# Feed-forward stages in units of two tiles, with another way to round to the four-bit grid

## The edit

A feed-forward stage goes through units of two tiles. Each step of h is one instruction for both tiles (704 elements a partition where it was 352). PSUM is one tensor of eight banks: gate uses banks 0 and 1, up 2 and 3, the transposes of h 4 and 5, the down product 6, all without alternation from unit to unit; the transposes of the input now write bank 0. The rounding has two steps instead of four: ScalarE writes the magnitude times 2^22 as bf16, and VectorE adds and subtracts the larger of it and a constant in one instruction each. The inverse scale of h is multiplied in by VectorE where it was GpSimd; for the input it stays on GpSimd. The statistics of the next batch stand at the end of the batch's second unit, and the first quantisation steps of that batch stand at the start of the unit that follows.

```diff
-        bank = [psum(f"bank{i}", [P, 512]) for i in range(8)]
+        banks = psum("bank", [P, 8, 512])
+        bank = [banks[:, i, :] for i in range(8)]
...
+        def grid_steps(y, val, mag, q, mx, nsc, nud, inv):
...
+            return [
+                lambda: nc.vector.tensor_reduce(mx[:, 0:blocks], yb, AX, ALU.max, apply_absolute_value=True),
+                lambda: nc.vector.tensor_scalar(nsc[:, 0:blocks], mx[:, 0:blocks], -1.0 / 6.0, -1e-12, ALU.mult, ALU.min),
+                lambda: nc.vector.tensor_scalar(nud[:, 0:blocks], mx[:, 0:blocks], NUDGE / 6.0, NUDGE * 1e-12, ALU.mult, ALU.max),
+                lambda: nc.vector.reciprocal(inv[:, 0:blocks], nud[:, 0:blocks]),
+                lambda: (nc.vector if len(q.shape) == 3 else nc.gpsimd).tensor_tensor(vb, yb, over(inv), ALU.mult),
+                lambda: nc.scalar.activation(mag, val, ACT.Abs, scale=2.0 ** 22),
+                lambda: nc.vector.scalar_tensor_tensor(val, mag, MAGIC, val, ALU.max, ALU.add),
+                lambda: nc.vector.scalar_tensor_tensor(val, mag, MAGIC, val, ALU.max, ALU.subtract),
+                lambda: nc.gpsimd.tensor_tensor(q_out, q_in, q_over, ALU.mult),
+            ]
...
         def ffn_vector(dve, name):
...
             def body(T, first, last):
...
-                    if not last and t == TPB - 2:
-                        ln_stats(dve, s, T, n + 1, F_LINKS)
...
+                for u in range(JF + 3 if last else JF):
+                    n, t = u // UPB + 1, u % UPB
...
                     if follows and t == 0:
+                        x_step(T, n, 0)
+                        x_step(T, n, 1)
                         x_step(T, n, 2)
+                        x_step(T, n, 3)
                     if follows and t == 1:
+                        x_step(T, n, 6)
+                    if u < JF:
+                        product(T, u, first, last)
+                    if follows and t == 1:
+                        x_step(T, n, 7)
+                    if u < JF:
+                        h_step(T, u, 1, first)
+                    if active(u - 1, JF, first, last):
+                        h_step(T, u - 1, 7, first)
+                    if u < JF:
+                        h_step(T, u, 2, first)
+                        h_step(T, u, 3, first)
+                        h_step(T, u, 4, first)
+                    if active(u - 1, JF, first, last):
+                        h_step(T, u - 1, 8, first)
+                    if u < JF:
+                        h_step(T, u, 5, first)
+                    if active(u - 3, JF, first, last):
+                        add_out(T, u - 3)
+                    if not last and t == UPB - 1:
+                        ln_stats(dve, s, T, n + 1, F_LINKS)
...
         def ffn_gpsimd(pool, name):
...
+                    if follows and t == 0:
                         x_part(T, n, 4)
                     if follows and t == 1:
+                        x_part(T, n, 8)
+                    if active(u - 1, JF, first, last):
+                        h_part(T, u - 1, 9, first)
+                    if not last and t == UPB - 1:
+                        ln_rstd(pool, s, T, n + 1, shifted=True)
...
         def ffn_scalar(act, name):
...
+                    if u < JF:
+                        silu(T, u, first)
+                    if active(u - 1, JF, first, last):
+                        magnitude_h(T, u - 1, first)
+                    if follows and t == 0:
+                        magnitude_x(T, n)
+                    if active(u - 2, JF, first, last):
+                        copy_h(T, u - 2, first)
+                    if follows and t == UPB - 1:
                         copy_x(T, n)
+                    if not last and t == UPB - 1:
                         ln_norm_scalar(act, s, T, n + 1)
...
         def ffn_tensor(pe, name):
...
+                    if u < JF:
+                        gate_up(T, u, first)
+                    if active(u - 2, JF, first, last):
+                        transpose_h(T, u - 2)
+                    if follows and t == UPB - 1:
+                        transpose_x(T, n, T.at(JF, u + 1))
+                    if active(u - 3, JF, first, last):
+                        down(T, u - 3)
```

More of the change, by code:

```diff
@@ L99, in macaron_kernel @@
         at = 0
[L100 to L105, removed]
+        UW = 2
+        f_x, f_xv = carve(S), carve(S)
+        f_xa = carve(S // 2).bitcast(BF16)
+        at_attn1 = at
+        f_sg = [carve(UW * F) for _ in range(2)]
+        f_h = [carve(UW * F) for _ in range(2)]
+        f_v = [carve(UW * F) for _ in range(2)]
+        f_q = [carve(UW * FT * P).rearrange("p (w k) -> p w k", w=UW) for _ in range(2)]
         f_xT = [carve(S), sb("f_xT1", [P, S])[:, :]]
-        f_qT = [carve(FT * P).rearrange("p (c t) -> p c t", c=FT) for _ in range(2)]
+        f_qT = [carve(UW * FT * P).rearrange("p (w c t) -> p w c t", w=UW, c=FT) for _ in range(2)]
+        f_a = carve(UW * F // 2).bitcast(BF16)
+        at = at_attn1
         a_q = [carve(S) for _ in range(2)]
@@ L246, in quant_steps @@
                 lambda: pool.tensor_tensor(qb, vb, over(sc), ALU.mult),
+            ]
+        XSTEPS = 9
+        X_ACT = 5
+        NUDGE = 1.0 + 2.0 ** -21
+        def grid_steps(y, val, mag, q, mx, nsc, nud, inv):
+            width = 1
+            for n in y.shape[1:]:
+                width *= n
+            blocks = width // BLK
+            yb, vb = (t.rearrange("p (b k) -> p b k", k=BLK) for t in (y, val))
+            over = lambda t: t[:, 0:blocks].rearrange("p (b a) -> p b a", a=1).broadcast_to([P, blocks, BLK])
+            if len(q.shape) == 3:
+                w = q.shape[1]
+                q_out = q.rearrange("p w (b k) -> p w b k", k=BLK)
+                q_in = val.rearrange("p (w b k) -> p w b k", w=w, k=BLK)
+                q_over = nsc[:, 0:blocks].rearrange("p (w b a) -> p w b a", w=w, a=1).broadcast_to([P, w, blocks // w, BLK])
+            else:
+                q_out, q_in, q_over = q.rearrange("p (b k) -> p b k", k=BLK), vb, over(nsc)
+            return [
[8 more added lines that the diff above has]
+                lambda: nc.gpsimd.tensor_tensor(q_out, q_in, q_over, ALU.mult),
             ]
@@ L559, in body @@
                         next_norm_vector(dve, name, s, T)
-                    if last and g in (CH + 8, CH + 10, CH + 12):
-                        next_quantise(dve, name, {CH + 8: (0, 1, 2, 3), CH + 10: (5,), CH + 12: (7, 8)}[g])
+                    if last and g in (CH + 8, CH + 12):
+                        next_quantise(dve, name, {CH + 8: (0, 1, 2, 3), CH + 12: (6, 7)}[g])
                     for n, o in ((1, 0), (2, CH)):
@@ L613, in body @@
                     next_rstd(pool, name, s, T)
-                    next_quantise(pool, name, (4, 9))
+                    next_quantise(pool, name, (4, 8))
                 else:
@@ L1173, in macaron_kernel, with chain_at, pair, units @@
         F_LINKS = TPB
[L1174 to L1187, removed]
+        UPB = TPB // UW
+        JF = 2 * UPB
+        CHAIN = 9
+        def chain_at(T, u, k):
+            return T.at(CHAIN * JF // 2, u // 2 * CHAIN + k)
+        def pair(i):
+            return banks[:, i:i + UW, 0:F]
+        def units(tile):
+            return tile.rearrange("p (w f) -> p w f", w=UW)
+        def h_steps(u):
+            b = u % 2
+            product = lambda: nc.vector.tensor_tensor(units(f_h[b]), pair(2), units(f_sg[b]), ALU.mult)
+            return [product] + grid_steps(f_h[b], f_v[b], f_a, f_q[b][:, :, 0:F], bmax[b], bscale[b], bnudged[b], binv[b])
         def x_steps():
             y = yn[:, :, :].rearrange("p t d -> p (t d)")
-            return quant_steps(nc.vector, nc.gpsimd, y, f_xv, f_xe, f_x, xmax, xscale, xnudged, xinv)
+            return grid_steps(y, f_xv, f_xa, f_x, xmax, xscale, xnudged, xinv)
         def ffn_vector(dve, name):
@@ L1197, in x_step @@
                 if k:
-                    dve.wait_ge(s["xq"], T.of(QSTEPS, n, k))
+                    dve.wait_ge(s["xq"], T.of(XSTEPS, n, k))
                 else:
@@ L1201, in x_step @@
                 x_steps()[k]().then_inc(s["xq"], 1)
[L1203 to L1213, removed]
@@ L1215, in body, with product @@
-            def body(T, first, last):
-                for j in range(JF + LAG + 1 if last else JF):
-                    n, t = j // TPB + 1, j % TPB
-                    follows = j < JF and not (last and n == 2)
-                    if not last and t == TPB - 2:
-                        ln_stats(dve, s, T, n + 1, F_LINKS)
-                    if last and j == TPB + 1:
-                        next_stats(dve, name, s, T, s["acc"], Turn(0, 2, base).of(TPB, 1))
-                    if last and j == TPB + 3:
-                        next_norm_vector(dve, name, s, T)
[L1227 to L1234, removed]
+            def product(T, u, first, last):
+                dve.wait_ge(s["sg"], T.at(JF, u + 1))
+                dve.wait_ge(s["u"], T.at(JF, u + 1))
```

(168 more changed lines are left out.)

25 lines of the change are left out of this document (7 added, 18 removed).

## The computation

```python
def fp4_quant_dequant(x):                       # blocks of 16
    scale = jnp.maximum(jnp.max(jnp.abs(xb), axis=-1, keepdims=True) / 6.0, 1e-12)
    xn = xb / scale
    idx = jnp.searchsorted(_MID, jnp.abs(xn))   # grid 0, .5, 1, 1.5, 2, 3, 4, 6
    return _GRID[idx] * jnp.sign(xn) * scale

gate = fp4_linear(x, w_gate)                    # 128 -> 352, x and w quantised
y = fp4_linear(x, w_up)
h = jax.nn.silu(gate) * y
return fp4_linear(h, w_down)                    # 352 -> 128, h quantised

x = x + 0.5 * _L1_ffn_ref(_layernorm(x), L1_ffn_w_gate, L1_ffn_w_up, L1_ffn_w_down)
```

## Baseline

| | |
|---|---|
| median of 3 runs | 1482.12 us (1481.2 to 1484.28) |
| the profiled execution's own time | 1483.81 us |
| its span in the profile | 1482.1 us |
| busy over the span: TensorE, VectorE, ScalarE, GpSimd | 87%, 66%, 49%, 21% |
| block maximum of the input of one batch to that of the next, first feed-forward stage (1107.33 to 1125.49 us) | 18.16 us |
| first and last product of gate and up on VectorE, first feed-forward stage | 1071.75 and 1208.56 us |
| its last addition to x ends | 1219.01 us |

### One profiled run, no edit

The page is one execution under the profiler, slowest core; times in us unless marked ns, Lnnn a source line. Parts: engine busy times, 40 slices in busy tenths (PEclk is TensorE's granted clock), DMA queues, the critical chain, the costliest instruction groups (busy, mean ns, idle before and its releaser), DMA issues. The chain is left out here.

```text
span 1482.1 us, 22429 instructions
## 1 busy us (share of the span) xinstructions
PE 1290.3 (87%) x5818; PEld 768.3 (52%) x5818; DVE 978.9 (66%) x3054; ACT 727.0 (49%) x1913; POOL 305.9 (21%) x407
## 2 busy tenths in 40 slices
PE   4999998899999999999999699999857668876674
PEld 3666665454545454555544366666534445544443
DVE  4566665566666666666665456665599976669995
ACT  3444443366565656666666344444444434344442
POOL 1000001111121112111111100000166641126663
PEclk8999999799999999999999899999989889988897
DMA  7222221000000000000000122222000000000001
GB/s 220 79 79 80 78 83 32 1 1 1 1 1 1 1 2 0 1 0 1 1 1 1 36 72 80 80 77 84 32 0 1 1 0 1 0 1 1 1 0 57
DMA packets 32407, 44.11 MB, mean 30 GB/s; under 512 B 3944, under 2 KB 14384, under 8 KB 32304
## 3 DMA queue, kind: packets, MB, share of 16 engines
q1 hardware_dynamic: 32304, 42.97, 9.5%
HBM read 40.60 MB, written 2.36 MB: 29 GB/s over the span
## 5 line engine op out<-in xcount | busy, mean ns | idle before, releaser
L995 DVE CUSTOM_DVE_ANT_0 bank<-bank,mask_kq 128x512 f32<-128x512 f32 (+3 forms) x512 | 236.2, 523 | 189.8 <-PE bank L870 189.8
L1096 ACT ACTIVATE arena<-bank,nmax 128x512 f32<-128x512 f32 (+3 forms) x512 | 264.4, 530 | 192.8 <-DVE nmax L995 192.8
L646 ACT ACTIVATE hbuf<-tbuf 128x512 f32<-128x512 f32 x256 | 161.2, 632 | 250.5 <-DVE tbuf L544 246.9
L544 DVE SCALAR_TENSOR_TENSOR tbuf<-bank,wb 128x512 f32<-128x512 f32 x256 | 175.2, 690 | 158.9 <-PE bank L750 143.5
L757 PE MATMUL bank<-hbuf,downT 128*128 128x512 f32 x512 | 263.3, 597 | 11.2 <-ACT hbuf L646 11.2
L748 PE MATMUL bank<-yT_hi,upT_hi 128*128 128x512 f32 x256 | 184.6, 721 | 0.6 <-DVEq L321 0.6
L870 PE MATMUL bank<-q,k 64*128 64x512 f32 (+3 forms) x1024 | 175.7, 462 | 4.9 <-DVE k L987 3.1
L1153 POOL TENSOR_TENSOR vscaled<-arena,rinv 128x512 f32<-128x512 f32 x64 | 66.9, 1045 | 458.9 <-DVE rinv L1000 458.9
L879 PE MATMUL bank<-arena,vscaled 128*64 128x512 f32 (+3 forms) x1024 | 152.0, 439 | 0.0
L870 PEld LDWEIGHTS bank<-q,k 64*128 64x128 f32 x1024 | 90.5, 188 | 89.6 <-issue 44.0
L1389 PE MATMUL bank<-fdT,arena 128*128 128x128 f32 x384 | 69.9, 326 | 68.2 <-ACT arena L1328 68.0
(11 more groups left out here) (167 smaller groups left out, 2218.7 us busy)
## 6 DMA issues: line engine op xcount, KB each, us to landing
wb<-w_scratch SPq DMA_DIRECT2D x128, 256.0 KB, 3.1
out_dram<-x_res SPq DMA_DIRECT2D x1, 2048.0 KB, 8.7
arena<-in_L_attn_W_qkv_dram SPq DMA_DIRECT2D x3, 512.0 KB, 8.9
arena<-in_L_ffn_w_down_dram SPq DMA_DIRECT2D x1, 1024.0 KB, 8.9
arena<-in_L_attn_W_o_dram SPq DMA_DIRECT2D x1, 512.0 KB, 6.9
x_res<-in_L_attn_x_dram SPq DMA_DIRECT2D x1, 256.0 KB, 2.7
w_scratch<-wT SPq DMA_DIRECT2D x16, 16.0 KB, 1.4
arena<-in_L_ffn_w_down_dram SPq DMA_DIRECT2D x1, 176.0 KB, 2.7
```

Of the source, the lines that this page charges most:

```text
L544: nc.vector.scalar_tensor_tensor(tbuf[g % 3][:, :], bank[g % 3][:, :], 0.0, wb[g // CPE % WBR][:, :], ALU.max, ALU.mult).then_inc(s["t"], 1)
L646: nc.scalar.activation(hbuf[g % 3][:, :], tbuf[g % 3][:, :], ACT.Square).then_inc(s["h"], 1)
L995: nc.vector.tensor_tensor_reduce(bank[c % 4][:, 0:w], bank[c % 4][:, 0:w], mask_kq[:, 0:w], -1.0, FAR, ALU.add, ALU.min, nmax[g % 2][:, m: ...
L1096: nc.scalar.activation(prob[g % 2][:, h, ROWS[kt]:ROWS[kt + 1]], bank[c % 4][:, 0:S - kt * P], ACT.Exp, scale=-1.0, bias=nmax[g % 2][:, m: ...
```

## Measured

Run time went up by 1.2%.

The changed kernel takes 1500.53 us (median of 4 runs, 1498.47 to 1502.44) where the kernel before takes 1481.66 us (median of 4, 1481.2 to 1484.28). The ratio is 1.0122, with a 95% interval of 1.0105 to 1.0140: 1.2% slower. The profiled execution took 1499.78 us, its span is 1498.0 us.

The account below looks back on a forecast made before the run. VectorE was taken to bound the feed-forward stages; waiting uses up the batch gain, stage ends save 10 us (1472 us), and waiting additions cost 6 us, giving 1478 us, range 1454 to 1503.

Parts of the forecast that it names:

- this wait, at 4.1 us: VectorE stands still about 4.1 us for GpSimd's reciprocal root, ScalarE's normalisation and three handovers, in batches with a successor.
- the gain that it had worked out: Feed-forward batch of four tiles: about 14.1 us instead of 18.16, 4.1 us less than before, without the normalisation wait.
- five wide steps: VectorE's product, maximum, inverse scale and two roundings in a unit, estimated at 0.8 to 0.9 us each.
- about 14.1 us of VectorE's work: VectorE's batch: two units together 10.6 us, 2.2 us for the input and 1.3 us of statistics.
- 0.5 us for the addition: Additions wait for the down product behind the input's transposes in TensorE's order: some 0.5 us a batch, 6 in all.
- what the mask lost to GpSimd in the kernel before: VectorE's bit mask takes 713 ns a tile instead of its shorter time while GpSimd is quiet; the change removes it.
- the way to a time of 1500 us: Strongest contrary way: TensorE, idle longer in each batch, falls to half clock; the down product comes 2 us late each time.
- 10 us less at the ends: Each stage's last two batches don't wait, gaining some 8 us together; 3 are lost as the pipeline empties: 5 a stage.
- the likeliest case: Whole kernel faster by over 0.2%, chance 0.47; within 0.2% had 0.13 and slower 0.40.

## Afterwards

### Why the prediction was wrong

**What decided the outcome: the statistics of the next batch stand right ahead of the step that needs them.** In the changed kernel VectorE stands still for 4.3 us in every batch that has a successor, from the end of the statistics over GpSimd's reciprocal root (2.21 us) and ScalarE's normalisation (1.65 us) to the block maximum. With the statistics one unit earlier and nothing else moved the changed kernel took 1458.43 us, 1.5% less than the kernel before; as the change has them it takes 1500.53 us, 1.2% more. The difference of the two ratios, 0.027 of 1480 us, is 40 us. The kernel before with only its statistics put as late took 1524.54 us against 1479.22. So the larger units and the new rounding are a gain, and the placement of one step turns it into a loss. The prediction had this wait, at 4.1 us, and was right that it uses up the gain that it had worked out.

**The step that failed: the sum for one batch was 18.7 us, and it measured 20.6.** The prediction wrote "0.8 to 0.9 us for each of five wide steps", about 14.1 us of VectorE's work, 4.1 us of waiting for the normalisation and 0.5 us for the addition. Measured in one batch of 20.62 us:

| term | predicted | measured |
|---|---|---|
| VectorE's work without the hold by GpSimd, with its small gaps (20.62 less the three below) | 14.1 | 14.2 |
| first rounding held by GpSimd: (1.54 - 0.68) + (1.25 - 0.88) | 0 | 1.23 |
| wait for the normalisation | 4.1 | 4.32 |
| addition waits for the down product | 0.5 | 0.90 |
| sum | 18.7 | 20.6 |

The steps themselves were sized well: VectorE was busy 15.11 us in this batch, 13.9 without the hold. What was left out is that the new rounding is held by GpSimd (it takes longer when it comes up while a GpSimd product runs): the prediction counted what the mask lost to GpSimd in the kernel before (713 ns a tile, 0.33 to 0.36 us at its shortest) as a cost that the change takes away, and gave the operation that replaces it no such cost. The trace of the kernel before could have warned of it: its last rounding step, with two operands in SBUF, took 0.46 us in 12 of 16 tiles and 1.10 us in the four where it came up some 0.4 us into a GpSimd product (1098 to 1171 us: busy us, mean ns):

```profile
L245 DVE TENSOR_TENSOR arena<-arena 128x352 f32<-128x352 f32 x16 | 9.9, 621 | 0.0
```

The rows of the changed kernel show the hold by its ends: a rounding that comes up during a GpSimd product ends a little less than one length of its own after that product (0.54 us for 0.68, 0.74 us for 0.88), while an addition that reads PSUM (0.42 us at 1108.69, in the middle of a GpSimd product) is not held. With GpSimd's last product cut to 16 elements of each tile of h and 16 of the input, the rest left out, the rounding took 0.88 and 0.68 us in the middle of the stage, and that kernel took 1472.96 us. With the magnitude in f32 the lengths were the same as in bf16 (1.54 and 1.25 us) and the kernel took 1501.66 us. So this operation, with two operands in SBUF, is held whatever the type of the magnitude. The Trainium skill's GPSIMD Engine Reference, section "Key points", says that GpSimd shares its SBUF interfaces with VectorE and contends with instructions in a 2-port perf mode or with two SBUF inputs; the rows agree for the second kind, in both directions (GpSimd's product 1.87 us beside such an instruction, 1.38 us alone). The mask of the kernel before has one operand and was held as well, so two operands are not the only way to it; no run here looks into that one.

**The wait of the addition was named, at half its size.** The prediction set 0.5 us for it and gave 2 us as the way to a time of 1500 us. It measured 0.90 us where the batch is steady: the down product stands behind the input's transposes, and TensorE, idle for 3.83 and 1.71 us ahead of them in the batch shown, ran at a granted clock of 0.50 there, the 1.2 GHz level, so that the down product took 2.77 us instead of 1.50. The Trainium skill's TensorE: Matmul & The Clock Gate, section "What's actually happening", gives 1.2 GHz as the idle state; the windows agree with that level. With the down product ahead of the transposes the wait went and the kernel took 1493.56 us; the larger part of what was missed in a batch was the hold. So it is luck that the time came out at the prediction's 1500 us: the way that it named to that time, a down product 2 us late in each batch, gave 0.4 us more than its 0.5, and the rest came from elsewhere.

**The sum over the kernel.** The prediction's terms for the two stages were 6 us more in 12 batches and 10 us less at the ends, 4 us less in all. Between the two profiles the 12 intervals from one input's block maximum to the next grew by 23.2 us (120.3 and 120.0 us against 108.2 and 108.9; the first two of each stage are shorter than 20.6), and the ends gave back only about 2: the two stages, from their own statistics to their last additions, grew by 13.4 and 7.9 us, 21.3 in all. The medians differ by 18.9 us. So the intervals were missed by 17 us and the ends by 8. In the intervals the hold made 13.3 us, where the prediction had nothing; the additions waited 8.1 us where it had 6, and the block maxima 50.9 us where 12 times 4.1 is 49.2: together the 17. At the ends the prediction had the last two batches of each stage 5 us shorter. From the last block maximum of the input to the last addition the two stages took 3.5 us more and 0.8 us less than before; what was gained, 4.7 us, came at their starts, of which the prediction said nothing. In the first stage a product waited 2.49 us for an up matmul at 1202.09, and the last two additions waited 5.06 and 1.76 us for down products, against 1.08 and 2.57 us for the last waits of this kind in the kernel before. The two profiles differ by 5.5 us the other way ahead of the first feed-forward stage, all of it by 876 us, in stages whose instructions the change leaves as they were; the kernel before with late statistics got to that stage 6.6 us sooner than the kernel before as well, so that part is not put down to the change, and its cause is open.

**What was right.** That VectorE bounds the stages, that a batch without hold and long waits would be about 4 us shorter (18.16 to 14.2 us, of which 3.0 us is busy time and the rest are short waits that the kernel before had), and that the late statistics cost as much as that. The time lies inside the range, which ended at 1503 us, but the side that the likeliest case stood on was wrong.

### What to carry to other kernels

When the order of a pipeline is rewritten, follow each chain that goes through other engines and back (here statistics, root, normalisation, block maximum) and see how much of the first engine's own work lies between its two ends; a chain that takes 4 us leaves no wait only where that engine has 4 us of other work meanwhile, and putting the first step one unit earlier was worth 40 us. When an operation that GpSimd held is replaced by another with two operands in SBUF, give the new one the same hold until a row shows that it is free. Size a wait for TensorE with its lower clock as well: here the down products behind the input's transposes took 2.5 to 2.8 us in every batch, against 1.50 us at full clock.

### What the runs showed that was not expected

- The hold between VectorE and GpSimd moves with the order of the work. With the statistics one unit earlier the input's rounding was free (0.69 us) and the unit's took 1.74 us instead of 1.25: GpSimd's product of the input now came later, behind the reciprocal root, and ran beside the unit's rounding from its start. The hold of a batch fell from 1.23 to 0.87 us.
- A fix can be worth more behind another: the down product ahead of the transposes gave about 6 us in the changed kernel and 15 us once the statistics stood earlier (1458.43 to 1443.67 us). In the profiles most of it fell to the first feed-forward stage; why the second gained so little is open.
- In the kernel before, the late statistics made VectorE wait 4.74 us, where about 3 had been worked out: the wait came ahead of the next tile's product already, since the normalisation stood ahead of that tile's silu in ScalarE's order. Less the short waits that it replaced, it cost some 4 us a batch.
